# Reordering the head of a two-layer attention kernel, and moving scores between its stages

### Which function is being tuned?

```python
# layer 0
q = Wq0 @ y + bq0;  k = Wk0 @ y + bk0;  v = Wv0 @ x + bv0      # per batch, 128 x 1024
attn = softmax(q_h @ k_h.T / sqrt(128))                        # 16 x 16 per head
o = Wo0 @ (attn @ v) + bo0 + x
h = (o - mean(o)) * rsqrt(var(o) + 1e-5) * gn_w + gn_b         # mean over the whole batch
# layer 1, on h and y as 4-D heads of 32
q = h @ (Wq + 2 * Aq @ Bq);  k = y @ (Wk + 2 * Ak @ Bk);  v = y @ (Wv + 2 * Av @ Bv)
p = softmax(q @ k.T / sqrt(32))
out = h + (p @ v) @ (Wo + 2 * Ao @ Bo)
```

### What does the change do?

In the head: y of batch 0 is issued in SyncE's queue, behind the first low-rank factors, and no longer in ScalarE's. The bias rows, the bias column and layer 0's Wq, Wk and Wo are loaded between the two halves of Wk and Wv, and the bias rows have a semaphore of their own. TensorE spreads the biases before the first `prep_product`, and turns layer 0's weights behind the first Gram product. It turns the identity matrix into an unused part of a bank 14, 4 and 6 times, ahead of `turn_y(0)`, `stack_lora` and `prep_product(0)`. The order of batch 0's pieces on TensorE, ScalarE and VectorE is changed. In the later stages: the last four query slots take no scores, output step 0 takes them in slots 13 and 15 alone, later steps in 1, 5, 7, 9, 13 and 15; the splits of operands and a few halves of the output weights stand in other slots around step 0.

```diff
--- before.py
+++ after.py
@@ -211,7 +211,7 @@
 
 
         S = {n: ctx.enter_context(nc.semaphore(n)) for n in (
-            "const", "y_in0", "y_in1", "x_in0", "x_in1", "w_raw0", "w_raw1", "w0_in", "cols_in", "lora_in_kv", "lora_in_q", "lora_in_o",
+            "const", "y_in0", "y_in1", "x_in0", "x_in1", "w_raw0", "w_raw1", "w0_in", "bias_in", "cols_in", "lora_in_kv", "lora_in_q", "lora_in_o",
             "wkv_in0", "wkv_in1", "lora_stack_kv", "lora_stack_q", "lora_stack_o", "lora_b_hi", "lora_b_lo", "lora_turn", "lora_hi", "lora_aT",
             "w0_turn", "bias_spread", "w0T", "bqk", "bq_scaled", "score_bias",
             "prep_mm", "prep_merged", "prep_hi", "wkv_lo_pool", "wkv_lo_dve", "prep_lo",
@@ -343,9 +343,10 @@
             if w < LAST_EARLY:
                 take = True
             elif w < QUERY_SLOTS:
-                take = w % 3 == 0
+                take = w % 3 == 0 and w < QUERY_SLOTS - 4
             else:
-                take = i in (1, 5, 7, 10, 13) and (i > 9 or pair not in log_steps)
+
+                take = i in (1, 5, 7, 9, 13, 15) and (i > 9 or 0 < pair and pair not in log_steps)
             if take:
                 score_slot[n] = w
                 score_at[w] = n
@@ -440,11 +441,11 @@
 
         WO_LOADS = {QUERY_SLOTS + w: i for i, w in enumerate((-31, -28, -23, -18))}
         WO_UPPER = {}
-        for m, halves in enumerate(((-24, -23), (-11, -10), (-7, -6), (-3, -2), (1, 3), (4, 5), (7, 8))):
+        for m, halves in enumerate(((-24, -23), (-11, -10), (-7, -6), (-3, -2), (0, 1), (4, 5), (8, 9))):
             for half, w in enumerate(halves):
                 WO_UPPER.setdefault(QUERY_SLOTS + w, []).append((m, half))
         WO_LOWER = {}
-        for m, halves in enumerate(((-18, -17), (-8, -7), (-4, -3), (-1, -1), (6, 7), (8, 9), (10, 11))):
+        for m, halves in enumerate(((-18, -17), (-8, -7), (-4, -3), (-2, -1), (6, 7), (8, 9), (10, 11))):
             for half, w in enumerate(halves):
                 WO_LOWER.setdefault(QUERY_SLOTS + w, []).append((m, half))
 
@@ -539,15 +540,14 @@
                           start=True, stop=True).then_inc(S["prep_mm"], 1)
 
             def turn_layer0():
-                pe.wait_ge(S["w0_in"], 6 * DMA)
-                pe.wait_ge(S["const"], CONST["ones"])
+                pe.wait_ge(S["w0_in"], 3 * DMA)
                 for i in range(3):
                     m = pe.transpose(bank(4)[:, i * P:(i + 1) * P], w0_raw[:, i, :], ident[:])
                 m.then_inc(S["w0_turn"], 1)
 
             def spread_biases():
-
-                pe.wait_ge(S["gram"], 1)
+                pe.wait_ge(S["bias_in"], 3 * DMA)
+                pe.wait_ge(S["const"], CONST["ones"])
                 for i in range(2):
                     m = pe.matmul(bank(5)[:, i * P:(i + 1) * P], ones_row[:], bias_rows[:, i, :], start=True, stop=True)
                 m.then_inc(S["bias_spread"], 1)
@@ -583,6 +583,9 @@
 
             def turn_gram(b):
                 ps = small_bank("gram", b)
+                if b == 0:
+
+                    pe.wait_ge(S["bqk"], 1)
                 pe.wait_ge(S["gram_m"], b + 1)
                 pe.transpose(ps[:, 0:P], gram_mixed[:], ident[:]).then_inc(S["gram_turn"], 1)
 
@@ -794,34 +797,41 @@
                                   probT[:, (GQ * k + g) % PROBS, :], start=True, stop=True)
                 m.then_inc(S["pv_mm"], 1)
 
+            def keep_on(n):
+
+                for _ in range(n):
+                    pe.transpose(bank(3)[:, 3 * P:4 * P], ident[:], ident[:])
+
+            pe.wait_ge(S["const"], CONST["ident"])
+            keep_on(14)
             turn_y(0)
+            keep_on(4)
             for half in range(2):
                 stack_lora("kv", half)
+            spread_biases()
+            keep_on(6)
             prep_product(0)
             prep_product(1)
             gram_products(0)
+            turn_layer0()
             prep_product(2)
             turn_gram(0)
-            turn_layer0()
             prep_product(3)
-            spread_biases()
             t1_product(0)
             kv_products(0, (0,))
             prep_product(4)
             score_product(0)
-            kv_products(0, (1,))
+            kv_products(0, (1, 2))
             prep_product(5)
+            n1_product(0)
+            prep_product(6)
+            mix_product(0)
             turn_y(1)
-            kv_products(0, (2,))
-            prep_product(6)
-            n1_product(0)
             kv_products(0, (3,))
             prep_product(7)
             kv_products(0, (4,))
-            mix_product(0)
-            kv_products(0, (5, 6))
             mixed_x(0)
-            kv_products(0, (7,))
+            kv_products(0, (5, 6, 7))
             for b in range(1, B):
                 gram_products(b)
                 last = b == B - 1
@@ -940,6 +950,8 @@
             def turn_layer0():
                 act.wait_ge(S["w0_turn"], 1)
                 act.copy(w0T[:].rearrange("p a b -> p (a b)"), bank(4)[:, 0:3 * P]).then_inc(S["w0T"], 1)
+
+            def keep_biases():
                 act.wait_ge(S["bias_spread"], 1)
                 act.copy(bqk[:].rearrange("p a b -> p (a b)"), bank(5)[:, 0:2 * P]).then_inc(S["bqk"], 1)
 
@@ -1057,31 +1069,30 @@
                 act.wait_ge(S["o_mm"], PRODUCTS * pair + 1)
                 act.copy(c_sb[:, 2, :], out_bank(pair, 0)).then_inc(S["kept"], 1)
 
-
-            act.dma_start(y_in[0][:], ctx_4096[0]).then_inc(S["y_in0"], DMA)
-            sum_y(0)
             for half in range(2):
                 round_yT(0, half)
             for half in range(2):
                 stack_lora("kv", half)
-            prep_round(0)
-            prep_round(1)
-            begin_gram(0)
-            prep_round(2)
-            turn_layer0()
+            keep_biases()
+            sum_y(0)
             act.wait_ge(S["bqk"], 1)
             scale_bias(0)
+            prep_round(0)
+            begin_gram(0)
+            turn_layer0()
+            prep_round(1)
+            prep_round(2)
+            split_x(0)
+            softmax0(0)
             prep_round(3)
-            split_x(0)
+            evacuate_n1(0)
             prep_round(4)
-            softmax0(0)
+            round_mix(0)
+            round_yT(1, 0)
             prep_round(5)
-            round_yT(1, 0)
-            evacuate_n1(0)
+            round_yT(1, 1)
             prep_round(6)
-            round_yT(1, 1)
             prep_round(7)
-            round_mix(0)
             sum_y(1)
             evacuate_kv(0)
             for b in range(1, B):
@@ -1448,33 +1459,34 @@
                 stack_lora("kv", half)
             rest_yT(0, 1)
             prep_merge(0)
-            prep_merge(1)
-            begin_gram(0)
-            prep_merge(2)
-            finish_gram(0)
-            prep_lower(1)
-            prep_merge(3)
+            dve.wait_ge(S["const"], CONST["mask"])
+            dve.wait_ge(S["bias_in"], 3 * DMA)
+            dve.tensor_scalar(bq_scaled[:], bq_col, SCORE0 * L, None, ALU.mult).then_inc(S["bq_scaled"], 1)
             dve.wait_ge(S["bqk"], 1)
-            evacuate_t1(0)
-            prep_merge(4)
-            dve.wait_ge(S["const"], CONST["mask"])
-            dve.wait_ge(S["cols_in"], 5 * DMA)
-            dve.tensor_scalar(bq_scaled[:], bq_col, SCORE0 * L, None, ALU.mult).then_inc(S["bq_scaled"], 1)
             dve.wait_ge(S["bq_scaled"], 1)
             dve.scalar_tensor_tensor(score_bias[:], bqk[:, 1, :], bq_scaled[:], score_bias[:],
                                      ALU.mult, ALU.add).then_inc(S["score_bias"], 1)
+            prep_merge(1)
+            begin_gram(0)
+            finish_gram(0)
+            prep_merge(2)
+            evacuate_t1(0)
+            prep_lower(1)
             softmax0_begin(0)
+            prep_merge(3)
+            softmax0_end(0)
+            prep_merge(4)
             prep_lower(3)
+            dve.wait_ge(S["cols_in"], 5 * DMA)
+            add_mix(0)
             prep_merge(5)
-            softmax0_end(0)
+            rest_mix(0)
             prep_merge(6)
             rest_yT(1, 0)
             prep_lower(5)
             prep_merge(7)
             rest_yT(1, 1)
-            add_mix(0)
             prep_lower(7)
-            rest_mix(0)
             for b in range(1, B):
                 partition_stats(b - 1)
                 begin_gram(b)
@@ -1560,9 +1572,10 @@
                     for which in {6: (3, 4), 9: (5, 6), 11: (7, 8, 9), 13: (10,)}.get(i, ()):
                         add_out(pair, which)
                 if -1 <= pair < PAIRS - 1:
-                    if i == 5:
+
+                    if i == (5 if pair else 12):
                         split_op(pair + 1, 0)
-                    if i == 9:
+                    if i == (9 if pair else 14):
                         split_op(pair + 1, 1)
 
         def gpsimd_program(pool):
@@ -1858,19 +1871,25 @@
                 sp.dma_start(out[b][:, of], h_blk[i][:]).then_inc(S[f"out{i}"], DMA)
 
             load_lora_a("kv")
```

(16 more changed lines are left out.)

### What does the profiler show before the change?

One profiled execution on the slowest core, in us unless ns is written; L12 is line 12 of the kernel. 1 busy time (PEld: TensorE's weight loads), 2 busy tenths in 40 slices (PEclk: granted clock), 3 DMA queues, 4 the chain that ended last, 5 costly groups with the idle time before them and its releaser, 6 DMA issues.

```text
span 1349.2 us, 23740 instructions
## 1 busy us (share of the span) xinstructions
PE 1327.3 (98%) x7135; PEld 1051.8 (78%) x7135; DVE 930.8 (69%) x2079; ACT 830.6 (62%) x2933; POOL 151.2 (11%) x125
## 2 busy tenths in 40 slices
PE   6999999999999999999999999989999999999999
PEld 5887888888888888888888888767667676766666
DVE  5676666666665777777767776596766777666666
ACT  4666666555540777777757776776656666665441
POOL 4343333222210000000000001400000000000000
PEclk9999999999999999999999999999999999999999
DMA  7456556666747887787768888988998999988872
GB/s 195 154 191 206 190 186 200 221 218 220 251 154 210 252 231 222 227 231 228 234 199 236 229 237 267 270 244 242 245 259 238 253 248 265 238 239 229 235 226 87
DMA packets 194817, 300.42 MB, mean 223 GB/s; under 512 B 26562, under 2 KB 93732, under 8 KB 194180
## 3 DMA queue, kind: packets, MB, share of 16 engines
q1 hardware_dynamic: 194548, 298.38, 76.5%
q10 hardware_dynamic: 144, 0.52, 0.1%
HBM read 213.88 MB, written 84.93 MB: 221 GB/s over the span
## 4 chain that ended last, share of the span: by engine, by line
PE 90%; DVE 2%; ACT 2%; DMA 2%; SPq 2%; issue 1%; POOL 1%; ACTq 0%; DVEq 0%; POOLq 0%
PE bank L688 25%; PE bank L730 22%; PE bank L579 11%; PE bank L749 7%; PE bank L782 5%; PE bank L793 5%; PE bank L641 3%; PE bank L659 2%; PE bank L566 2%; PE bank L516 2%; PE bank L604 1%; PE bank L674 1%; PE bank L609 1%; PE bank L623 1%; DMA q_stack<-lse_dram 1%
## 5 line engine op out<-in xcount | busy, mean ns | idle before, releaser
L1022 ACT ACTIVATE bank<-bank,negs 128x128 f32<-128x128 f32 x1024 | 348.0, 340 | 186.8 <-DVE negs L1303 186.6
L688 PE MATMUL bank<-hT,wq 128*128 128x512 f32 x1488 | 390.4, 400 | 0.0
L730 PE MATMUL bank<-wo,op 128*128 128x512 f32 x1344 | 345.4, 394 | 1.2 <-issue 1.2
L688 PEld LDWEIGHTS bank<-hT,wq 128*128 128x128 f32 x1488 | 263.9, 189 | 46.1
L730 PEld LDWEIGHTS bank<-wo,op 128*128 128x128 f32 x1344 | 249.0, 189 | 52.7 <-issue 2.4
L1298 DVE TENSOR_REDUCE maxes<-bank 128x4 f32<-128x512 f32 x256 | 175.5, 686 | 115.8 <-PE bank L749 115.1
L1039 ACT ACTIVATE probT<-bank 128x512 f32<-128x512 f32 x256 | 151.6, 604 | 106.3 <-PE bank L782 102.5
L1022 ACT ACTIVATION_READ_ACCUMULATOR bank<-bank,negs 128x1 f32 x1024 | 208.6, 204 | 0.0
L579 PE MATMUL bank<-wkv_hi,yT 128*128 128x512 f32 x512 | 202.2, 422 | 0.0
L749 PEld LDWEIGHTS bank<-k_stack,q_stack 96*128 96x128 f32 x1024 | 150.4, 191 | 16.3 <-issue 0.5
L749 PE MATMUL bank<-k_stack,q_stack 96*128 96x128 f32 x1024 | 147.3, 266 | 0.3 <-DMA q_stack<-q_dram 0.3
(11 more groups left out here) (169 smaller groups left out, 1627.9 us busy)
## 6 DMA issues: line engine op xcount, KB each, us to landing
q_stack<-q_dram SPq DMA_DIRECT2D x256, 256.0 KB, 4.0
q_dram<-q_part SPq DMA_DIRECT2D x64, 512.0 KB, 4.3
q_stack<-q_dram SPq DMA_DIRECT2D x256, 128.0 KB, 4.4
x_in<-in_x SPq DMA_DIRECT2D x32, 512.0 KB, 5.3
h_dram<-h_out SPq DMA_DIRECT2D x32, 512.0 KB, 2.7
h_in<-h_dram SPq DMA_DIRECT2D x32, 512.0 KB, 3.6
k_stack<-k_dram SPq DMA_DIRECT2D x128, 128.0 KB, 3.3
h_blk<-h_dram SPq DMA_DIRECT2D x64, 256.0 KB, 5.0
```

The costliest lines, as they stand in the source:

```text
L688: m = pe.matmul(bank(u % 2).rearrange("p (a n) -> p a n", a=2), wq[:, block, part, c, :], hT[(group + 1) % 2][:, :, of, c, :], start=c == ...
L730: mm = pe.matmul(out_bank(pair, m), op[m][:, of, c, :], wo[m][w][:, c, :], start=c == 0 and of == 0 and w == 0, stop=c == GROUP - 1 and of ...
L1022: act.activation(part, part, ACT.Exp, bias=negs[:, n % RING, j:j + 1], scale=SCORE1, accum_out=sums[:, score_column(k), g, j:j + 1]).then_ ...
```

### How long did it take before?

| | |
|---|---|
| median of three runs | 1348.73 us (1348.39 to 1350.85) |
| profiled execution: its own time, its span | 1351.12 us, 1349.2 us |
| TensorE busy | 1327.3 us, 98% |
| VectorE, ScalarE, GpSimd busy | 930.8, 830.6, 151.2 us |
| from 10 to 15 us: TensorE, VectorE, ScalarE busy | 3.52, 3.77, 2.25 of 5 us |
| from 25 to 30 us: the same | 3.87, 4.78, 3.25 of 5 us |
| granted TensorE clock, all stretches read | 1.00 |

### Did it help?

The kernel needs nearly the same time, 0.47% less.

| | before | changed |
|---|---|---|
| median, five runs each | 1349.24 us (1348.39 to 1350.85) | 1342.90 us (1340.86 to 1344.42) |
| ratio | | 0.9953, 95% interval 0.9940 to 0.9966 |
| profiled execution: time, span | 1351.12, 1349.2 us | 1342.90, 1341.1 us |
| TensorE busy | 1327.3 us | 1325.8 us |

The change saves 6.3 us, between 4.6 and 8.1 us by the interval. The two profiled executions are 8.1 us apart in span, so the traces overstate it somewhat: each is one execution.

What follows compares the result with a forecast made beforehand. TensorE, busy for 98% of the span, was taken to set the end. From 1348.7 us, 3.5 for the head and 1.5 for the later stages came off, giving 1343.7 us, between 1340.5 and 1347.3.

Steps and rivals of the forecast that it cites:

- TensorE is full, so only its idle or slow time can be won, and the head's gain carries to the end: Whole kernel: TensorE, busy for 98% of the span, sets the end; batch 0 ending sooner carries through.
- The head gives 3.5 us: Head: the end of batch 0 comes 3.5 us sooner, after about 2 us of VectorE queueing and the later first merge.
- The chain's 1.58 us for the score bias goes: Head, VectorE: the score bias sits 1.58 us between scores and softmax; made before the scores, it leaves the chain.
- About 4 us come from the earlier biases: Head: bias rows take 4.45 us until landing at 16.61; loading them earlier wins about 4 us of that wait.
- The first merge slips by about 1.5 us: Head, counted against the gain: the first merge waits for the spread biases and six turns, about 1.5 us.
- The idle turns are worth little alone: Head: 24 idle turns bring fast 512-column products (0.40 for 0.63 us) sooner, worth little alone because VectorE feeds TensorE.
- Of 4.0 us of waits before the output steps 1.5 us are won: Before the output steps: TensorE waits 1.8, 1.0 and 1.2 us; moved scores and later splits win 1.5 of 4.0 us.
- Six scores per output step may make TensorE wait: Output steps: part of the strongest contrary case, with a slipped merge and VectorE-limited head, about 1350 us; slower had 0.05.

### Why was the prediction right, and where its terms were off?

The prediction was 1343.7 us, in 1340.5 to 1347.3, and faster with a chance of 0.80; measured were 1342.90 us, ratio 0.9953 (0.9940 to 0.9966). The gain was 6.3 us where 5.0 were forecast. The main cause has two parts. At the change from the query stage to the output stage TensorE waited for ScalarE, and moving scores, operand splits and output weights out of that place took 2.2 us of such waits away: with the old head kept, the changes in the later stages gave 3.0 us (ratio 0.9978, 0.9969 to 0.9987). And the reordered head lets the stages behind it start sooner: with the later stages put back it gave 2.3 us (ratio 0.9983, 0.9974 to 0.9992). The forecast had 3.5 us for the head, 1.2 too many, and 1.5 us for the later stages, 1.5 too few. That the two misses nearly cancel is luck. The two halves measured alone add up to 5.3 us; multiplied, their ratios give 0.9961, inside the interval of the whole.

- **TensorE is full, so only its idle or slow time can be won, and the head's gain carries to the end.** It held. In the trace of the changed kernel the second batch's Gram products start 3.62 us sooner and `mixed_x` behind them 3.63 us. With the head alone changed they start 5.15 us sooner, and the span is 6.5 us shorter, 1.18 us of it a wait that only the trace before has.
- **The head gives 3.5 us.** The size is near in the trace of the changed kernel (3.62 us), and too large against the timed head alone, 2.3 us with an interval of 1.1 to 3.5 us. The difference goes with TensorE's clock, which the forecast left out: of eleven executions of the head alone the three at a mean granted clock of 1.000 took 1343.91 to 1344.89 us, 3.4 to 4.4 us below the 1348.27 us of the old kernel, and the five at 0.996 or 0.997 took 1346.29 to 1347.72 us.
- **The chain's 1.58 us for the score bias goes.** This term was mis-read. Made earlier, the score bias takes 0.35 us, but the stall stayed on the chain: the division that ends the softmax took 1.58 us in its place (0.29 us in the old kernel). Both times GpSimd was at its subtraction of 2.4 us for the low part of x, and the VectorE instruction ended with it, within 0.2 us. So by the traces the 1.58 us were the price of a collision, not of the instruction, and the reordering moved the collision. No run took GpSimd's work away. The Trainium skill, "GPSIMD Engine Reference", section 1, says that GpSimd shares its ways into SBUF with VectorE and that VectorE's instructions with two SBUF inputs or in a two-port mode contend with it. The traces agree for two SBUF inputs: the score bias stretched, while a merge of 0.68 us that reads a bank of PSUM kept its 0.68 us beside the same subtraction. The division has one SBUF input, and no trace shows in which mode it ran.
- **About 4 us come from the earlier biases.** The transfer did land earlier, at 11.62 us and not at 16.61. But 4 us was too much for it: the 4.45 us in the chain are the time from issue to landing, and TensorE itself stood still for 0.76 us of it. With the early loads alone, and the old order of work, the ratio was 0.9995 (0.9986 to 1.0004), although one trace had the second Gram products 2.49 us sooner. How the head's gain is shared between the loads and the order of work is not settled.
- **The first merge slips by about 1.5 us.** It slipped from 13.04 to 13.53 us, 0.5 us. The later y cost nothing, since the low-rank factors were the later of the two waits: TensorE even began to turn them at 8.07 us, where it had begun at 8.71.
- **The idle turns are worth little alone.** It held: in the old kernel they gave 1.0009 (1.0000 to 1.0018), and the changed kernel without them took 1340.81 us (ratio 0.9949, 0.9937 to 0.9961) where it takes 1342.90 with them (0.9953). That they are what brings the fast products to the new head did not hold: without them its first two merging products took 0.74 us together, with them 0.71, and in the old kernel 1.19.
- **Of 4.0 us of waits before the output steps 1.5 us are won.** The mechanism was right, the size half of what was measured, 3.0 us. The 4.0 us were themselves misread: 0.6 of them are two waits inside the output steps, at 1017.53 and 1228.49 us, which the change leaves, so 3.4 us could be won. The waits of 0.64, 0.54 and 1.02 us for ScalarE went wholly, and the one of 1.18 us at an output product came down to 0.28 us in the kernel with the later changes alone and 0.65 us with all. I had no reason in the rows to count only 1.5 us. ScalarE ran 41 instructions between 880 and 900 us before and 19 after; with the scores' slots moved and nothing else, the ratio was 0.9981 (0.9969 to 0.9993), and the 1.0 us wait stayed.
- **Six scores per output step may make TensorE wait.** They did not: inside the output steps the changed kernel shows two waits for the probabilities, of 0.29 us each, as many and as long as before.

### What carries over to other kernels?

Where an engine has a backlog at the border of two stages, look at what else was placed there that could run in a stage with room: moving such work won as much here (3.0 us) as a rebuilt head (2.3 us). Before counting a long instruction as a saving, find another instance of it, or the same size elsewhere: if that is much shorter, look for what ran beside it; here moving the instruction let the next one pay. Filler products on TensorE made its products fast in the old kernel and won nothing there, since a transfer and VectorE held the chain; ask what holds the chain before adding them. Where the executions of one kernel spread, set their times beside their granted clocks before judging a change by its median.

### What did the runs show of the hardware?

While GpSimd subtracted one 128x1024 tile in SBUF from another, a VectorE instruction with two SBUF inputs of 128x128 took 1.57 us instead of 0.35, a scaling in place of 128x128 took 1.58 us instead of 0.29, and a subtraction of 128x512 took 2.03 us instead of 0.68. GpSimd's own time hardly changed (2.37, 2.38 and 2.46 us). A merge that reads PSUM (0.68 us) and a reduction of one SBUF operand (0.29 us) kept their times beside it.

TensorE's clock in a head of this kind differs from one execution to the next. The windows view of the changed kernel gives, by stretch, its length, the busy time of TensorE, its weight loads, VectorE, ScalarE and GpSimd with their instructions, the granted clock (third from the end), the DMA share and GB/s. It shows the upper level of 2.4 GHz until 13 us, and then:

```profile
13.00:14.00 1.00, 1.00 (x7) 0.92 (x6) 0.47 (x1) 0.90 (x3) 0.00 (x0) 0.76 1.10 386
14.00:15.00 1.00, 1.00 (x7) 1.00 (x5) 0.88 (x4) 0.87 (x2) 0.04 (x1) 0.50 1.06 411
15.00:16.00 1.00, 1.00 (x6) 1.00 (x6) 0.64 (x2) 0.27 (x1) 1.00 (x1) 0.50 1.02 211
```

0.50 is 1.2 GHz. It fell at 13.5 us, after TensorE had waited 2.50 us for the bias transfer and had worked again since 11.67, and it rose near 17 us. The kernel with the reordered head alone, the same code up to there, waited 2.04 us and kept 1.00:

```profile
14.00:15.00 1.00, 0.96 (x7) 0.59 (x5) 0.98 (x3) 1.00 (x3) 0.42 (x1) 1.00 1.05 419
```

Its second Gram products start 1.53 us sooner than the changed kernel's (28.31 against 29.84). In the changed kernel without the turns the clock fell too, near 13.1 us, after a wait of 1.27 us, so the length of the last wait alone doesn't decide it. The times follow it: the five timed executions of the changed kernel took 1340.86 and 1340.99 us at a mean granted clock of 1.000, 1342.90 us at 0.999, 1343.01 us at 0.998 and 1344.42 us at 0.997. All eleven executions of the old kernel with the turns added read 0.996 to 0.999, and four of the five of the changed kernel without the turns read 1.000. Whether the turns bring the fall on is not shown, since a reading of 1.00 is not proof of speed here. The kernel before reads 1.00 in all of its head while its 512-column products take 0.63 us until about 23 us: there the durations tell the level, and the granted clock does not.
